# An attention-and-experts layer: two row-max visits and the fills of the next row moved earlier, and the merged attention rows turned by DMA instead of by TensorE

### What does this kernel compute?

```python
xn = layernorm(x)                                  # x: (8, 512, 256) fp16
Q, K, V = rope(xn @ qw), rope(xn @ kw), xn @ vw     # 16 heads of 16
weights = softmax(Q @ K.T / 16 - 1e10 * (1 - tril))
merged  = (weights @ V).reshape(batch, seq, 256)    # fp32
attn    = merged @ ow
scores  = sigmoid(l2norm(xn) @ l2norm(gate_w).T)    # 16 experts
combine = top 8 of scores, divided by their sum, zero elsewhere
y_e     = (silu(xn @ w_gate[e]) * (xn @ w_up[e])) @ w_down[e]
shared  = (silu(xn @ sw_gate) * (xn @ sw_up)) @ sw_down
out     = x + attn + sum_e combine[:, e] * y_e + shared
```

### Which lines change?

Four things are changed. The fills of the attention steps are placed two steps earlier (the last two one step earlier). Visits 0 and 1 move from (unit 2, gap 1) and (3, 2) to (1, 1) and (3, 1); visits 6 and 7 move from (10, 2) and (12, 1) to (11, 1) and (12, 2), and the last piece of the layer norm from (11, 2) to (10, 2). The visit of row block 2 of head group 3 is no longer cut by VectorE, so TensorE adds its mask. The merged rows are split from SBUF, the high part by ScalarE and the low part by GpSimd, turned by four transposing DMAs, and projected in unit 5; the first down product now starts the output banks. The factor `HS` goes into the row of ones behind the values.

```diff
-MASKED = [k for k, v in enumerate(VISITS) if len(v) == 2]
+MASKED = [k for k, v in enumerate(VISITS) if len(v) == 2 and v != visit(2, 3)]
...
-    early = {12: ["logits"], 14: ["qk0", "route"], 16: ["qk1", "rope0"], 18: ["qk2", "rope1"],
-             20: ["qk3", "rope2"], 22: ["rope3"], 24: ["cT"], 27: ["v01"], 30: ["v23"]}
+    early = {10: ["logits"], 12: ["qk0", "route"], 14: ["qk1", "rope0"], 16: ["qk2", "rope1"],
+             18: ["qk3", "rope2"], 20: ["rope3"], 22: ["cT"], 26: ["v01"], 29: ["v23"]}
...
-    for part, where in enumerate(((4, 2), (7, 1), (7, 2), (11, 2))):
+    for part, where in enumerate(((4, 2), (7, 1), (7, 2), (10, 2))):
...
-    slots = [(2, 1), (3, 2), (5, 1), (6, 2), (8, 1), (9, 2), (10, 2), (12, 1), (14, 1), (15, 1)]
+    slots = [(1, 1), (3, 1), (5, 1), (6, 2), (8, 1), (9, 2), (11, 1), (12, 2), (14, 1), (15, 1)]
...
+        mparts = sb("mparts", [P, NT, 2, D], F16)
+        mT16 = mT[:, :, :].rearrange("p k s -> p (k s)").bitcast(F16).rearrange("p (k s) -> p k s", k=2 * KD)
...
+            def turn_merged(b):
+                sp.wait_ge(m_lo, b + 1)
+                for t in range(NT):
+                    sp.dma_start_transpose(mT16[:, :, t * P:(t + 1) * P],
+                                           mparts[:, t, :, :].rearrange("p a d -> p (a d)")).then_inc(mT_in, 16)
...
                 if not first:
                     turn_qk(n)
+                    turn_merged(n - 1)
...
-            pool.memset(vaug[:, :, :, HD:HD + 1], 1.0)
+            pool.memset(vaug[:, :, :, HD:HD + 1], 1.0 / HS)
...
                     if e >= 1:
                         low(b, e - 1)
+                    if e == 1:
+                        pool.wait_ge(m_hi, b + 1)
+                        pool.tensor_tensor(mparts[:, :, 1, :], merged[:, :, :], mparts[:, :, 0, :],
+                                           ALU.subtract).then_inc(m_lo, 1)
...
                         if e == 1 and gap == 0:
-                            act.wait_ge(xres_in, 16 * (b + 1))
-                            for k in range(KD):
-                                act.wait_ge(mT_full, KD * b + k + 1)
-                                act.activation(mhi[:, k, :], aux[:, k, :], ACT.Copy, scale=HS).then_inc(m_hi, 1)
+                            act.wait_ge(norm_done, NG * (b + 1))
+                            act.wait_ge(mT_in, 16 * NT * b)
+                            act.activation(mparts[:, :, 0, :], merged[:, :, :], ACT.Copy).then_inc(m_hi, 1)
...
             def normalise(b, g):
+                if g == 0:
+                    dve.wait_ge(m_lo, b)
...
-                        if e == 1 and gap == 0:
-                            for k in range(KD):
-                                dve.wait_ge(m_hi, KD * b + k + 1)
-                                dve.scalar_tensor_tensor(out=mlo[:, k, :], in0=aux[:, k, :], scalar=HS, in1=mhi[:, k, :],
-                                                         op0=ALU.mult, op1=ALU.subtract).then_inc(mT_out, 1)
...
+                if k == 0 and not (isinstance(n, int) and n == 0):
+                    pe.wait_ge(aux_out, aux_no(n, "v23"))
+                    pe.wait_ge(norm_done, NG * n)
...
-            def merged_by_head(b, more):
...
-                        last = nc.tensor.transpose(aux[:, k, t * P:(t + 1) * P], merged[:, t, k * P:(k + 1) * P], id32[:, :])
-                    last.then_inc(mT_full, 1)
...
             def down(b, e):
                 pe.wait_ge(lo_done, UNITS * b + e + 1)
+                if e == 0:
+                    pe.wait_ge(oT_out, NG * (b + 1))
...
             def project(b):
-                pe.wait_ge(mT_out, KD * (b + 1))
+                pe.wait_ge(mT_in, 16 * NT * (b + 1))
...
-                        if e == 1 and gap == 0:
-                            merged_by_head(b, more)
-                        if e == 2 and gap == 0:
+                        if e == 5 and gap == 0:
                             project(b)
```

More of the change, by code:

```diff
@@ L216, in layer @@
             sem(n) for n in ("pv_done", "oT_out", "o_full", "orec_done", "norm_done"))
-        mT_full, m_hi, mT_out = sem("mT_full"), sem("m_hi"), sem("mT_out")
+        m_hi, m_lo, mT_in = sem("m_hi"), sem("m_lo"), sem("mT_in")
         g_full, u_full, silu_done, gu_done = (sem(n) for n in ("g_full", "u_full", "silu_done", "gu_done"))
@@ L330, in body @@
                     send_c(b + 1, False)
+                else:
+                    turn_merged(b)
                 if ahead:
@@ L973, in down @@
                     for h, part in ((hhi, 0), (hhi, 1), (hlo, 0)):
-                        last = mm(out_t[t], h[:, e % 4, tok], wd[:, part, e, :], start=False, stop=(e == UNITS - 1 and h is hlo),
+                        last = mm(out_t[t], h[:, e % 4, tok], wd[:, part, e, :],
+                                  start=(e == 0 and t % 2 == 0 and part == 0 and h is hhi), stop=(e == UNITS - 1 and h is hlo),
                                   skip_group_check=True)
@@ L984, in project @@
                             mm(out_t[t], part[:, k, t * P:(t + 1) * P], ows[:, k, :],
-                               start=(t % 2 == 0 and k == 0 and part is mhi), stop=False, skip_group_check=True)
+                               start=False, stop=False, skip_group_check=True)
             def body(b, more):
```

### What did one profiled run look like?

The page is one execution under the profiler, slowest core; times in us unless marked ns, Lnnn a source line. Parts: engine busy times, 40 slices in busy tenths (PEclk is TensorE's granted clock), DMA queues, the critical chain, the costliest instruction groups (busy, mean ns, idle before and its releaser), DMA issues.

```text
span 811.7 us, 15469 instructions
## 1 busy us (share of the span) xinstructions
PE 719.2 (89%) x5610; PEld 381.3 (47%) x5610; DVE 559.1 (69%) x912; ACT 435.2 (54%) x685; POOL 459.7 (57%) x434
## 2 busy tenths in 40 slices
PE   3455999899999999999999999999999999998997
PEld 1331355534555355534555255552555445552665
DVE  6794779865996779856898559866598668740321
ACT  3784833396336833377335763367533873358432
POOL 4294366753667356643767346662467536663675
PEclk9655999999999999979999799997999999999999
DMA  7602541332213131232123123130232321221000
GB/s 208 203 1 61 205 83 52 91 98 53 84 79 110 42 95 52 75 113 53 58 77 105 57 53 105 63 106 25 58 104 65 110 53 58 82 92 40 2 1 27
DMA packets 78343, 62.87 MB, mean 77 GB/s; under 512 B 55776, under 2 KB 72048, under 8 KB 74224
## 3 DMA queue, kind: packets, MB, share of 16 engines
q1 hardware_dynamic: 78320, 62.59, 26.5%
HBM read 45.27 MB, written 4.46 MB: 61 GB/s over the span
## 4 chain that ended last, share of the span: by engine, by line
PE 57%; DVE 19%; issue 10%; ACT 9%; DMA 3%; POOL 1%; SPq 0%; DVEq 0%; ACTq 0%; POOLq 0%
PE psum L974 12%; PE psum L958 10%; PE psum L966 10%; PE psum L925 7%; DVE qkpad L680 6%; ACT probs L490 5%; PE psum L911 5%; DVE qkpad L676 2%; DVE psum L671 2%; DVE xn L599 2%; PE psum L937 2%; DMA qkT<-qkpad 2%; PE psum L844 2%; PE psum L882 2%; DVE act L710 2%
## 5 line engine op out<-in xcount | busy, mean ns | idle before, releaser
L402 POOL TENSOR_TENSOR act<-act,cbc 128x512 f32<-128x512 f32 x136 | 172.8, 1270 | 174.7 <-DVE act L710 174.7
L505 ACT ACTIVATE act<-psum 128x512 f32<-128x512 f32 x136 | 81.2, 597 | 244.9 <-PE psum L958 244.9
L490 ACT ACTIVATE probs<-psum 128x1024 f32<-128x1024 f32 (+3 forms) x256 | 168.6, 704 | 40.5 <-PE psum L911 37.8
L974 PE MATMUL psum<-wd,hhi 128*128 128x256 f16 x1088 | 186.0, 273 | 0.7 <-POOL hlo L406 0.7
L406 POOL TENSOR_TENSOR hlo<-act,hhi 128x512 f16<-128x512 f32 x136 | 157.5, 1158 | 10.6 <-ACT hhi L511 10.6
L393 POOL TENSOR_SCALAR_AFFINE_SELECT probs<-probs 128x512 f32<-128x512 f32 x128 | 87.0, 688 | 122.9 <-ACT probs L490 122.5
L680 DVE TENSOR_REDUCE qkpad<-psum 128x4 f16<-128x1536 f32 (+2 forms) x96 | 148.4, 1581 | 6.7 <-PE psum L882 5.7
L966 PE MATMUL psum<-xnT,wu 128*128 128x512 f16 x544 | 139.9, 380 | 10.0 <-DVE act L710 9.6
L974 PE MATMUL psum<-wd,hlo 128*128 128x256 f16 x544 | 148.3, 273 | 0.0
L710 DVE SCALAR_TENSOR_TENSOR act<-psum,act 128x512 f32<-128x512 f32 x136 | 93.4, 687 | 77.8 <-PE psum L966 76.6
L958 PE MATMUL psum<-xnT,wg 128*128 128x512 f16 x544 | 140.1, 380 | 0.0
(11 more groups left out here) (104 smaller groups left out, 675.6 us busy)
## 6 DMA issues: line engine op xcount, KB each, us to landing
cbc<-c_scratch SPq DMA_DIRECT2D x32, 1024.0 KB, 4.8
out_y<-mT SPq DMA_DIRECT2D x16, 256.0 KB, 2.5
xn<-in_L_attn_x SPq DMA_DIRECT2D x8, 256.0 KB, 3.0
cbc<-in_L_ffn_w_down SPq DMA_DIRECT2D x1, 2048.0 KB, 9.4
xres<-in_L_attn_x SPq DMA_DIRECT2D x8, 256.0 KB, 2.7
qkT<-qkpad SPq DMA_TRANSPOSE x56, 3.2
xnT_next<-xn SPq DMA_TRANSPOSE x28, 2.4
c_scratch<-cT SPq DMA_DIRECT2D x8, 32.0 KB, 1.6
```

Of the source, the lines that this page charges most:

```text
L402: pool.tensor_tensor(a, a, cbc[:, e, :], ALU.mult).then_inc(h_done, 1)
L490: act.activation(probs[:, g % 2, 2 * pr:2 * pr + 2, POFF[j]:POFF[j] + n], ps[:, 2 * pr:2 * pr + 2, 0:n], ACT.Exp, scale=1.0 / 16.0).then_i ...
L974: last = mm(out_t[t], h[:, e % 4, tok], wd[:, part, e, :], start=False, stop=(e == UNITS - 1 and h is hlo), skip_group_check=True)
```

### How long did it take before?

| | before |
|---|---|
| time, median of 3 runs | 806.59 us (806.44 to 810.91) |
| the profiled execution | 813.87 us, of which the span is 811.7 us |
| TensorE (PE) busy | 719.2 us, 89% of the span |
| VectorE (DVE) busy | 559.1 us, 69% |
| GpSimd (POOL) busy | 459.7 us, 57% |
| ScalarE (ACT) busy | 435.2 us, 54% |
| chain that ended last | PE 57%, DVE 19%, issue 10%, ACT 9%, DMA 3% |
| one sequence, from 248.2 to 340.1 us | 91.9 us, PE busy 85.5, DVE 71.1, POOL 53.6, ACT 50.5 |
| four gate or four up products of a unit (L958, L966) | 0.86 us |
| twelve down products of a unit (L974) | 1.31 us |
| sixteen products of the projection (L984) | 1.82 us |
| four mask products of a visit (L877) | 0.22 us |
| VectorE reading the up product (L710) | 0.69 us |
| GpSimd, one 128x512 subtraction of the low part (L406) | 1158 ns |

### What was expected?

TensorE was taken to bound the expert units, VectorE close behind. Terms summed to +0.3 us per sequence, +2 over seven, about 2 more in the last; VectorE's lead might return more, giving 806 us, between 797 and 815.

### What happened to the run time?

Faster: a run takes 0.74% less time than it did.

The changed kernel takes 801.81 us (median; 799.43 to 806.30), the kernel before beside it 808.64 us (805.37 to 810.91): a ratio of 0.9926, with a 95% interval of 0.9901 to 0.9950. It is 0.7% faster.

A forecast was written before the change was run, and what follows sets the result against it.

The forecast's parts named there:

- earlier fills: Attention steps' fills placed earlier: perhaps 0.3 us per sequence given back.
- VectorE's lead: VectorE being nearly 4 us ahead may return more than the summed terms, making 806 us the likeliest time.
- The slow case: DMA path 2 us longer than estimated, none of the stall recovered by later units: about 818 us.
- The wait behind visit 0: Unit 1: visit 0 keeps VectorE from unit 2's up product; TensorE idles about 2 us, where about 1 stood.
- The wait of the projection: Merged rows arrive about 14 us after the last normalisation, TensorE after roughly 13: a stall of about 1 us.
- The time taken off TensorE: Eight transposes (0.87 us) removed, eight mask products (2 x 0.22 us) added: 0.43 us less per sequence.
- The gain in units 6 to 16: VectorE loses 2.6 us of work, so some 1.0 us of TensorE's idle 2.1 us is given back.

### Why was the prediction right in its bounds, and which terms were off?

The prediction was 806 us, between 797 and 815 us and most likely within 1% of before. Measured are 801.81 us against 808.64, 0.7% faster, so both bounds held, while a gain clear of the measurement's uncertainty was not forecast. The main cause of the outcome is the earlier fills of the attention steps: with the earlier fill steps alone, the kernel before took 798.0 us against 806.24, and the changed kernel without them took 811.88. Everything else in the change together loses a little.

The way to the number did not hold. The terms that were added up come to about 4 us more than before, where the same stretches measure about 6 us less; the step from that sum back to 806 us, that VectorE's lead might return more, had no working, and units 6 to 16, where it would show, gave back no more than their own term. So it is in part luck that the time fell near the middle of the range. The slow case does not come out of its terms either: it was put at 818 us, outside the stated range, and 2 us more in each of seven sequences on that sum would be about 825 us.

By stretch of one sequence (us; the last row once per run):

| stretch | before | after | forecast | measured |
|---|---|---|---|---|
| units 0 to 6 | 20.02 | 20.24 | -0.87 + 1 + 1 = +1.13 | +0.22 |
| units 6 to 16 | 36.83 | 36.22 | +0.44 - 1.0 = -0.56 | -0.61 |
| unit 16 to the next first gate | 35.05 | 33.80 | -0.3 | -1.25 |
| last sequence | 60.67 | 63.90 | +2 | +3.23 |

- **The earlier fills were put at 0.3 us per sequence and gave 1.25.** This term was the furthest off, and no reason was given for its size: TensorE's idle time had been counted in the expert units alone, 2.9 of 55.1 us. In this stretch, the attention, it was idle 3.52 of 35.05 us, 2.8 us of it waiting for exponentials. The two value products, put one step earlier, fill two of those waits (0.88 and 0.39 us before, 0.22 and none after); with these two alone put back, the stretch took 34.57 us, so they are 0.8 of the 1.25 us. The work did not shrink, it moved into waiting time.
- **The wait behind visit 0 was right.** Visit 0 moved to unit 1, where VectorE cuts and reduces it before it reads the next up product; the forecast was about 2 us of idle time on TensorE, in place of about 1. Measured is one wait of 1.8 us in unit 3, where waits of 0.8 and 0.3 us stood.
- **The wait of the projection was too large for most sequences, too small for the last.** Forecast was 1 us, as the merged rows were to come about 14 us after the last normalisation and TensorE after 13; TensorE waited 0.2 us. The normalisation ended at 285.7 us, TensorE was there at 299.2 and the last DMA landed at 299.3, 13.6 us after it; a DMA landed in 2.5 us and not in the 3.3 us taken from the larger DMAs of the queries and keys. The last sequence has no visits, so TensorE is early there: it waited 2.7 us for the rows, whose last DMA took 3.49 instead of 2.51 us, and 1.0 us for a down product's low part, which GpSimd makes after its extra subtraction and which no term named, against 0.4 us less work: 3.23 us lost where 2 were forecast. With the projection in unit 8 the last sequence took 61.05 us, 2.85 less. The loss differs from trace to trace: with VectorE's cut put back the last sequence took 62.94 us, as that DMA landed in 2.5 us, and in three other variants with the projection in unit 5 it took 65.3 to 65.6 us, with the clock at 0.50 in part of it.
- **The time taken off TensorE was used up by the new waits.** Its busy time in units 0 to 6 fell by 0.75 us with the eight transposes gone, its idle time rose by 0.97, of which about 0.8 is the longer wait behind visit 0 and 0.2 the projection's. That the projection's place is part of the loss, the run with it in unit 8 shows: 1.06 us less in each ordinary sequence, and 788.09 us in all. No run moves the transposes alone, or visits 0 and 1 alone, so what each is worth by itself was not shown. The work of splitting the rows into fp16 parts, now done before they are turned, went from VectorE (1.3 us per sequence) to GpSimd (2.1 us); ScalarE's share stayed, 1.05 us after 1.1. The Trainium skill, page "DMA: Bandwidth & Descriptors", section "DMA Transpose (X-bar)", allows a transposing DMA 2-byte types (bf16, fp16) only, on what it calls the ucode-transpose path. The trace agrees as far as it goes: all 116 such DMAs here move fp16.
- **The gain in units 6 to 16 was right in size (0.56 forecast, 0.61 measured), but not by all the parts that were named.** The cut that VectorE no longer makes in one visit is worth nothing: with it back, these units took 36.17 us. The new places of visits 6 and 7 cost 0.28 us: with the old ones they took 35.94. What is left is that VectorE is ahead after the first units, with visits 0 and 1 done earlier and no low part of the merged rows to make; that this is the cause rests on exclusion.

### What carries over to other kernels?

On an engine that is busy 90% of a stage, look at where the remaining waits stand before moving work to another engine: two independent products of 0.6 us, each put one step earlier into a wait for another engine, shortened a sequence by 0.8 us here, while the 0.75 us of work taken off TensorE in the first units came back as waits. When a piece of work goes to a longer path over two engines and a DMA queue, place its consumer by the case that arrives earliest, here the last sequence, which has nothing to put between: three units later, the projection cost that sequence 2.85 us less.

### What did the runs show of the hardware?

The two profiled executions lie 12.7 us apart and the medians only 6.8; TensorE's clock makes 8.6 us of the 12.7, while the start up to the first gate product is 1.8 us longer in the trace after. In the trace before, the granted clock was 0.50 for 10 to 14 us early in three attention stretches, from 354.1, 449.7 and 545.3 us; the first of them, and the stretch of the sequence it stands in:

```profile
354.10:364.40 10.30, 10.30 (x68) 2.35 (x68) 4.24 (x23) 6.83 (x12) 3.11 (x5) 0.50 0.24 75
...
341.28:379.97 38.69, 35.57 (x298) 14.37 (x296) 23.92 (x59) 30.00 (x48) 17.11 (x22) 0.87 0.26 75
```

In the trace after, it happened once:

```profile
623.80:634.10 10.30, 10.30 (x54) 1.92 (x52) 6.41 (x27) 7.08 (x13) 2.67 (x5) 0.50 0.13 41
```

Each cost 3.6 to 5.1 us (38.69 instead of 35.05 here), 12.4 us in the trace before and 3.8 us in the trace after. The Trainium skill, page "TensorE: Matmul & The Clock Gate", section "Part 1: The HAM clock gate (the "warmup" mystery)", states two levels, 2.4 GHz and a default of 1.2 GHz. The two traces agree: every granted clock on record in them is 1.00 or 0.50, and a row with a share between, as 0.87 above, is the mean of a stretch with both. In the 12.8 us before the clock fell at 354.1 us TensorE was busy 11.20 us, and in the same stretch of the sequence that kept its clock 11.17 us.

```profile
341.28:354.10 12.82, 11.20 (x90) 6.31 (x87) 8.92 (x17) 10.14 (x15) 8.38 (x11) 1.00 0.44 134
249.38:262.20 12.82, 11.17 (x90) 6.29 (x87) 8.96 (x17) 10.12 (x15) 8.36 (x10) 1.00 0.45 134
```

So the busy time of TensorE did not tell which sequence would lose its clock, and whether the change makes such falls rarer in the attention was not shown: one trace of each kernel is too few.

In units 0 to 6 of the changed kernel there were falls that the kernel before does not show there. In the traces of the kernel before and of that kernel with the earlier fills alone, the clock stayed at 1.00 there in all 16 sequences; in the six traces with the moved visits and the DMA path it fell there in 8 of 48, each time between 0.3 us before and 1.7 us after the end of a new wait: five times the 1.8 us behind visit 0, three times the 2.5 to 2.7 us before the projection of the last sequence. One of them, in the changed kernel with the fills of before:

```profile
467.84:489.40 21.56, 19.74 (x133) 10.79 (x129) 13.15 (x16) 7.94 (x13) 13.57 (x11) 0.92 0.44 111
```

Each cost 1.3 to 1.7 us (21.56 instead of 20.25 here). Most of these waits passed without one, the trace after among them, so the wait alone did not decide it; what the falls add to the medians was not shown.
